# Reordered context loads, experts' pieces split by VectorE and ScalarE, and the low half of Wq on VectorE

### What is the reference?

```python
x = x + xattn(layernorm(x), ctx, w_sim, b_sim, W_qv, b_qv)
#   Sim = h@w1 + ctx@w2 + (h*w3)@ctx.T + b;  A = softmax(Sim);  hq = A@ctx
#   hc = softmax(max(Sim)) @ h;  [h, hq, h*hq, h*hc] @ W_qv + b_qv
x = x + attn(layernorm(x), Wq, bq, Wk, bk, Wv, bv, Wo, bo)
#   rotary, causal softmax, @ Wo + bo
h = layernorm(x)
top = argmax(h @ gate_w);  score = sigmoid(max(h @ gate_w))
shared = (silu(h @ sh_gate) * (h @ sh_up)) @ sh_down
y[e] = (silu(h*score @ rt_gate[e]) * (h*score @ rt_up[e])) @ rt_down[e]
x = x + shared + y[top]
```

### What was edited?

Four things change. (1) In cross attention the queue's loop no longer sends the whole of W_qv before context pair 23: at steps q = 32 to 34 it sends pairs 23 to 25, at q = 35 pair 26, then the wait for the last score and a first part of W_qv, and one more part after each of pairs 27 to 29. (2) In the feed-forward part ScalarE makes the high half and VectorE the low half of every piece from the seventh on; GpSimd makes none of them. (3) The host lays the pieces out in the order of use, so that each partition's 8 KB of a piece lie together in memory; before, a partition's part was four rows of 2 KB. (4) VectorE makes the low half of Wq, after the halves of the weighted encoding and before the first sum of the following layer norm; GpSimd did so before.

```diff
--- before.py
+++ after.py
@@ -418,18 +418,17 @@
             sp.dma_start(m.c[:, C_HEAD:], d["consts"][:, C_HEAD:]).then_inc(consts_loaded, 16)
             for q in range(SLOTS):
                 load_ctx(q)
-            for q in range(SLOTS, PAIRS + 10):
+            for q in range(SLOTS, PAIRS + 9):
 
                 if q < PAIRS:
                     load_ctxT(q)
-                if q == PAIRS:
+                if SLOTS <= q - 9:
+                    load_ctx(q - 9)
+                if q == PAIRS + 3:
                     sp.wait_ge(scored, TILES)
-                    sp.dma_start(m.w1[:, :, :], d["W_qv"][0]).then_inc(w14_loaded, 16)
-                    sp.dma_start(m.w4[:, :, :], d["W_qv"][3]).then_inc(w14_loaded, 16)
-                    sp.dma_start(m.w2[:, :, :], d["W_qv"][1]).then_inc(w23_loaded, 16)
-                    sp.dma_start(m.w3[:, :, :], d["W_qv"][2]).then_inc(w23_loaded, 16)
-                if SLOTS <= q - 9 < PAIRS:
-                    load_ctx(q - 9)
+                if PAIRS + 3 <= q < PAIRS + 7:
+                    k = (0, 3, 1, 2)[q - PAIRS - 3]
+                    sp.dma_start((m.w1, m.w2, m.w3, m.w4)[k][:, :, :], d["W_qv"][k]).then_inc(w14_loaded if k % 3 == 0 else w23_loaded, 16)
             sp.wait_ge(exped, TILES - 8)
             sp.dma_start(m.wkv[:, 0, :, :], d["Wk"].rearrange("(c p) n -> p c n", p=P)).then_inc(wkv_loaded, 16)
             sp.dma_start(m.wkv[:, 1, :, :], d["Wv"].rearrange("(c p) n -> p c n", p=P)).then_inc(wkv_loaded, 16)
@@ -738,8 +737,6 @@
                 lo(w3_hi, c + 1, m.w3l[:, c, :], m.w3[:, c, :], m.w3h[:, c, :]).then_inc(w3_lo, 1)
             for k in range(2):
                 lo(wkv_hi, k + 1, m.wkvl[:, k, :, :], m.wkv[:, k, :, :], m.wkvh[:, k, :, :])
-            for c in range(DC):
-                lo(wq_hi, c + 1, m.wql[:, c, :], m.wq[:, c, :], m.wqh[:, c, :])
 
         @block.vector
         def _(dve):
@@ -928,6 +925,9 @@
                 times_enc(c)
                 eh_rest(c - 1)
             eh_rest(DC - 1)
+            for c in range(DC):
+                dve.wait_ge(wq_hi, c + 1)
+                dve.tensor_tensor(m.wql[:, c, :], m.wq[:, c, :], m.wqh[:, c, :].bitcast(F32), ALU.subtract)
             for t in range(NT - 1):
                 ln.vector_sum(dve, t)
                 ln.vector_scale(dve, t)
@@ -935,21 +935,36 @@
                     ln.vector_lo(dve, t - 1)
 
 
+SHARED = -1
+
+
+def piece_order():
+    order = [(SHARED, name, half) for name, half in (
+        ("gate", 0), ("up", 0), ("gate", 1), ("up", 1), ("down", 0), ("down", 1))]
+    for e in range(E):
+        order += [(e, "gate", 0), (e, "up", 0), (e, "gate", 1), (e, "up", 1)]
+        if e:
+            order += [(e - 1, "down", 0), (e - 1, "down", 1)]
+    return order + [(E - 1, "down", 0), (E - 1, "down", 1)]
+
+
+def laid_pieces(arrays):
+
+    laid = []
+    for e, name, half in piece_order():
+        w = arrays["sh_" + name] if e == SHARED else arrays["rt_" + name][e]
+        w = w[half * 4 * P:(half + 1) * 4 * P] if name == "down" else w[:, half * 512:(half + 1) * 512]
+        laid.append(w.reshape(4, P, 512).transpose(1, 0, 2))
+    return np.ascontiguousarray(np.stack(laid))
+
+
 class Pieces:
 
 
     SLOTS = 6
-    SHARED = -1
-
     def __init__(self, m, d, sem):
         self.m, self.d = m, d
...
+        self.order = piece_order()
         self.loaded = [sem(f"piece_loaded{k}") for k in range(self.SLOTS)]
         self.hi_made = [sem(f"piece_hi_made{k}") for k in range(self.SLOTS)]
         self.lo_made = [sem(f"piece_lo_made{k}") for k in range(self.SLOTS)]
@@ -958,13 +973,7 @@
         return self.order.index((e, name, half))
 
     def load(self, sp, n):
-        e, name, half = self.order[n]
-        w = self.d["sh_" + name] if e == self.SHARED else self.d["rt_" + name][e]
-        if name == "down":
-            w = w[half * 4 * P:(half + 1) * 4 * P, :].rearrange("(c p) n -> p c n", p=P)
-        else:
-            w = w[:, half * 512:(half + 1) * 512].rearrange("(c p) n -> p c n", p=P)
-        sp.dma_start(self.m.piece[n % self.SLOTS][0][:, :, :], w).then_inc(self.loaded[n % self.SLOTS], 16)
+        sp.dma_start(self.m.piece[n % self.SLOTS][0][:, :, :], self.d["pieces"][n]).then_inc(self.loaded[n % self.SLOTS], 16)
 
     def raw_loaded(self, eng, n):
         eng.wait_ge(self.loaded[n % self.SLOTS], 16 * (n // self.SLOTS + 1))
@@ -973,10 +982,6 @@
     def scalar_hi(self, act, n):
         raw, hi = self.raw_loaded(act, n)
         act.activation(hi[:, :, :], raw[:, :, :], ACT.Copy).then_inc(self.hi_made[n % self.SLOTS], 4)
-
-    def vector_hi(self, dve, n):
-        raw, hi = self.raw_loaded(dve, n)
-        dve.tensor_copy(hi[:, :, :], raw[:, :, :]).then_inc(self.hi_made[n % self.SLOTS], 4)
 
     def pool_hi(self, pool, n, zeros):
         raw, hi = self.raw_loaded(pool, n)
@@ -1428,8 +1433,6 @@
     first_used = sem("first_of_pair_used")
     pieces = s.pieces
     count = len(pieces.order)
-    BY_POOL = 3
-    BY_VECTOR = 6
     ps = m.ps
     ident = m.const(C_IDENT, P)
     HALF = INNER // 2
...
@@ -1478,8 +1481,6 @@
                 if n == 2 * pieces.SLOTS - 1:
                     split_tokens(0)
                     split_tokens(1)
-                if n % BY_POOL == BY_POOL - 1:
-                    pieces.lo(pool, n)
                 for e in range(2, E):
 
                     if n == pieces.number(e - 1, "gate", 0) + 4:
...
@@ -1674,8 +1675,7 @@
 
             def split(before, end):
                 for n in range(before, min(end, count)):
-                    if n % BY_VECTOR:
-                        pieces.scalar_hi(act, n)
+                    pieces.scalar_hi(act, n)
 
 
             s.ln2.scalar_keep(act, NT - 2)
@@ -1790,10 +1790,7 @@
 
             def split(before, end):
                 for n in range(before, min(end, count)):
-                    if n % BY_VECTOR == 0:
-                        pieces.vector_hi(dve, n)
-                    if n % BY_POOL != BY_POOL - 1:
-                        pieces.lo(dve, n)
+                    pieces.lo(dve, n)
 
             def select(half):
                 if half:
@@ -2053,6 +2050,9 @@
     nc = bacc.Bacc("TRN2", target_bir_lowering=False, num_devices=1)
     arrays = {_NAMES[k]: np.ascontiguousarray(v) for k, v in inputs.items()}
     arrays["consts"] = constants()
+    arrays["pieces"] = laid_pieces(arrays)
+    for name in ("sh_gate", "sh_up", "sh_down"):
+        del arrays[name]
     ctx = arrays["ctx"].reshape(PAIRS, 2 * P, D)
     arrays["ctx"] = np.ascontiguousarray(ctx.reshape(PAIRS, 2, P, D).transpose(0, 2, 1, 3))
     arrays["ctxT"] = np.ascontiguousarray(ctx.reshape(PAIRS, 2 * P, DC, P).transpose(0, 3, 2, 1))
```

More of the change, by code:

```diff
@@ L1449, in _ @@
                     sp.wait_ge(first_used, before // 2 + 1)
-                elif e == pieces.SHARED:
+                elif e == SHARED:
                     sp.wait_ge(sh_out if name == "down" else sh_in, 4 * (half + 1) if name == "up" else NT)
@@ L1492, in shared_part @@
                 for name, bank in (("gate", k % 2), ("up", 2 + k % 2)):
-                    n = pieces.number(pieces.SHARED, name, k // 4)
+                    n = pieces.number(SHARED, name, k // 4)
                     hi, lo = pieces.wait(pe, n)
@@ L1565, in _ @@
             for half in range(2):
-                n = pieces.number(pieces.SHARED, "down", half)
+                n = pieces.number(SHARED, "down", half)
                 hi, lo = pieces.wait(pe, n)
```

### What did one profiled run look like?

The page is one execution under the profiler, slowest core; times in us unless marked ns, Lnnn a source line. Parts: engine busy times, 40 slices in busy tenths (PEclk is TensorE's granted clock), DMA queues, the critical chain, the costliest instruction groups (busy, mean ns, idle before and its releaser), DMA issues. The chain is left out here.

```text
span 891.0 us, 10858 instructions
## 1 busy us (share of the span) xinstructions
PE 805.4 (90%) x3894; PEld 667.5 (75%) x3894; DVE 561.9 (63%) x772; ACT 415.6 (47%) x707; POOL 449.3 (50%) x277
## 2 busy tenths in 40 slices
PE   4999999999999949999885688999999898897987
PEld 3878888888888838777764588977888676686865
DVE  5325444544454428974499988643583769999792
ACT  5446554555455427653445455522141255564550
POOL 1655444654476416966367991160012256587552
PEclk9999999999999979999998799999999999899999
DMA  8333232322232062320203100200221658796761
GB/s 319 95 96 95 95 95 95 95 95 94 95 95 71 1 259 74 117 95 1 95 1 141 48 1 1 96 1 1 95 95 47 236 197 283 270 351 220 267 204 47
DMA packets 43524, 104.27 MB, mean 117 GB/s; under 512 B 3024, under 2 KB 4304, under 8 KB 42960
## 3 DMA queue, kind: packets, MB, share of 16 engines
q1 hardware_dynamic: 43472, 103.59, 34.2%
HBM read 102.53 MB, written 1.05 MB: 116 GB/s over the span
## 5 line engine op out<-in xcount | busy, mean ns | idle before, releaser
L989 POOL TENSOR_TENSOR piece_lo<-piece,piece_hi 128x2048 fp32r<-128x2048 f32 x22 | 110.2, 5010 | 153.4 <-ACT piece_hi L975 152.9
L755 DVE TENSOR_TENSOR partial_max<-partial_max,banks 128x512 f32<-128x512 f32 x60 | 41.2, 687 | 147.5 <-PE banks L459 147.5
L684 POOL TENSOR_TENSOR ctx_lo<-ctx,ctx_hi 128x512 fp32r<-128x512 f32 x64 | 84.5, 1320 | 88.2 <-ACT ctx_hi L570 88.0
L684 POOL TENSOR_TENSOR ctxT_lo<-ctxT,ctxT_hi 128x512 fp32r<-128x512 f32 x64 | 82.8, 1294 | 89.5 <-ACT ctxT_hi L566 89.3
L989 DVE TENSOR_TENSOR piece_lo<-piece,piece_hi 128x2048 fp32r<-128x2048 f32 x32 | 112.1, 3523 | 6.2 <-ACT piece_hi L975 5.9
L457 PE MATMUL banks<-g_hi,ctxT_hi 128*128 128x512 f32 x256 | 100.6, 393 | 3.6 <-DVE g_lo L838 2.5
L502 PE MATMUL banks<-probsT_hi,ctx_hi 128*128 128x512 f32 x256 | 101.5, 396 | 0.4 <-issue 0.4
L503 PE MATMUL banks<-probsT_hi,ctx_lo 128*128 128x512 f32 x256 | 100.4, 392 | 0.0
L504 PE MATMUL banks<-probsT_lo,ctx_hi 128*128 128x512 f32 x256 | 100.2, 391 | 0.0
L459 PE MATMUL banks<-g_lo,ctxT_hi 128*128 128x512 f32 x256 | 100.1, 391 | 0.0
L458 PE MATMUL banks<-g_hi,ctxT_lo 128*128 128x512 f32 x256 | 100.1, 391 | 0.0
(11 more groups left out here) (253 smaller groups left out, 1938.6 us busy)
## 6 DMA issues: line engine op xcount, KB each, us to landing
ctxT<-in_ctxT SPq DMA_DIRECT2D x32, 512.0 KB, 3.6
ctx<-in_ctx SPq DMA_DIRECT2D x32, 512.0 KB, 3.3
piece<-in_rt_gate SPq DMA_DIRECT2D x16, 1024.0 KB, 5.1
piece<-in_rt_up SPq DMA_DIRECT2D x16, 1024.0 KB, 5.4
piece<-in_rt_down SPq DMA_DIRECT2D x16, 1024.0 KB, 5.2
w_qv<-in_W_qv SPq DMA_DIRECT2D x4, 1024.0 KB, 7.8
w_q<-in_Wq SPq DMA_DIRECT2D x1, 2048.0 KB, 8.0
w_o<-in_Wo SPq DMA_DIRECT2D x1, 2048.0 KB, 8.3
```

What stands on the lines that cost most here:

```text
L684: return pool.tensor_tensor(out, raw, hi.bitcast(F32), ALU.subtract)
L755: dve.tensor_tensor(part, part, ps[:, score_bank(n), :], ALU.max).then_inc(maxed, 1)
L989: eng.tensor_tensor(lo[:, :, :], raw[:, :, :], hi[:, :, :].bitcast(F32), ALU.subtract).then_inc(self.lo_made[n % self.SLOTS], 1)
```

### What were the times without the change?

| | before |
|---|---|
| device time, median of 3 runs (lowest to highest) | 894.79 us (892.88 to 895.5) |
| profiled execution: its own time, its span | 892.78 us, 891.0 us |
| TensorE busy (PE) | 805.4 us, 90% |
| VectorE busy (DVE) | 561.9 us, 63% |
| ScalarE busy (ACT) | 415.6 us, 47% |
| GpSimd busy (POOL) | 449.3 us, 50% |
| mean granted TensorE clock | 0.969 of full speed |
| DMA, share of 16 engines by the load queue | 34.2%, 103.59 MB |

### What was expected?

TensorE was taken to set the pace, with VectorE at 17.1 us an expert leaving little slack. 894.8 less 13 us in cross attention and 10 us in the experts gave 872 us, range 863 to 882.

### What happened to the run time?

Change in run time: -4.1%.

The kernel after takes 858.07 us (857.41 to 858.82, 4 runs) against 894.92 us before (892.88 to 895.5), a ratio of 0.9592 with a 95% interval of 0.9575 to 0.961: 36.9 us less, where 22.8 were forecast, and below the stated range. Its profiled execution has a span of 856.3 us against 891.0.

A forecast was written before the change was run, and what follows sets the result against it.

The forecast's parts named there:

- The late context pair: End of cross attention: sending pairs 23 to 25 ahead of the wait takes back TensorE's 12.0 us stand, 13 us with clock.
- The experts: Experts' stretch: an expert takes 18.9 us instead of 20.6, 1.7 less, over some six experts 10 us.
- VectorE alone would become the limit: Experts, the slower case: an expert takes 23.5 us, 20 us lost over seven, 902 us; chance of slower 0.02.
- GpSimd in VectorE's way: Experts: a VectorE subtraction takes 2.28 us undisturbed, 6.35 beside GpSimd's 4.6 us one; six need 17.1 with small operations.
- VectorE's casts: Experts: a VectorE cast beside GpSimd's subtraction was read at 5.60 us; no separate gain was given for it.
- A faster DMA from longer rows: Experts: laid-out pieces get near 397 GB/s of busy time from 356, 15.8 us for an expert's 6.3 MB, not 17.7.
- The low half of Wq on VectorE: Four 128x1024 subtractions, estimated 4.6 us, fall where VectorE waits for TensorE's products: 0 us.
- TensorE's clock: Cross attention: 1 us of lowered clock taken back with the 12.0 us stand; no clock term for the experts.

### Why the forecast had the direction right and the size wrong

The kernel went from 894.9 to 858.1 us, 36.9 us, where 872 us and 23 us were forecast. The main cause of the gain, 22.1 us of it, is the new split of the experts' pieces, which takes GpSimd's subtractions out of VectorE's way: with the split of before put back alone the kernel took 880.15 us. The other cause, 14.6 us, is the order of the context loads: with the old order alone it took 872.65 us.

- **The late context pair, forecast at 13 us: right.** Before, the queue sent 4 MB of W_qv ahead of context pair 23, ScalarE waited 15.1 us in one piece for that pair, and TensorE 12.0 us for the scores that ScalarE had not yet copied. After, neither wait is there; the end of cross attention comes 13.2 us earlier in the trace, and the old order alone costs 14.6 us. The parts of W_qv, sent later now, are waited for by nobody on TensorE's path.
- **The experts, forecast at 10 us: the step that failed.** The mechanism, less work for VectorE and no GpSimd beside it, was right; the term was mis-sized: the part gained 22 us. The forecast put an expert at 18.9 us after the change, adding 1.3 us to TensorE's 17.6 because VectorE, with 17.1 us of work, seemed to leave little slack. Measured, TensorE needs 17.29 and an expert takes exactly that. VectorE's near-full load costs nothing there: from 725 to 775 us it was busy 49.3 of the 50 us, and TensorE 50.0. The likely reason, not tested with fewer slots, is that the six slots of pieces let VectorE run ahead, so that it only has to keep up on average; even with a cast an expert added, 18.3 us of work, most experts kept their 17.3 us. (The 17.1 us of work was about right, though the 3.4 us in it are five small operations of 0.68 us and not four.) So the gain per expert was 3.3 us from 20.6 and not 1.7, and it came over seven intervals and not six. The 20.6 us of before, read from one stretch of 40 us, is near the mean, 17.3 + 24.3 / 7 = 20.8, but by luck.

  The stalls come unevenly: the seven intervals between the experts' results were 22.3, 23.7, 17.3, 32.4, 17.3, 23.2 and 11.7 us, and are 17.3, 17.3, 17.3, 25.5, 17.3, 17.3 and 11.7 after. Four of the seven lose 5 to 7 us, 24.3 in all, against the 10 forecast from 1.7 us over six experts; 2.0 are given back ahead of the first, where VectorE stands 5.6 us for a high half that ScalarE has not made. That VectorE alone would become the limit, the way to end slower that was feared (902 us), did not happen.
- **GpSimd in VectorE's way: right as a mechanism, and the larger part.** The forecast read it from one 6.35 us subtraction beside a 4.6 us one. The full price is in the averages: VectorE spent 112.1 us on 32 low halves and spends 111.6 on 48. With only the low halves back on GpSimd the kernel took 874.5 us, 16.4 more. That contention alone costs time, without late halves from GpSimd, shows in a kernel where GpSimd did 14 unused subtractions of about 4 us and no piece depended on them: 888.4 us, 30.3 more. What share GpSimd's own late halves had before is not priced apart; TensorE waited 3.9 us for them and 11.5 for VectorE's. The Trainium skill, "SBUF — State Buffer", section "Who interferes with whom", says that a VectorE instruction with both inputs in SBUF contends with a GpSimd instruction that reads SBUF, and that one with at most one SBUF input, outside the 2-port performance modes, does not. The trace of the kernel with the unused subtractions agrees on both: VectorE's subtractions go from 4.5 us a pair to 7.1 and 8.0, while a multiplication with one input in PSUM keeps its 0.67 us in the middle of GpSimd's operation. But one SBUF input is not enough to be safe: VectorE's cast of a piece, which has one, took 5.60 us beside GpSimd's low half in the kernel before, and 1.2 us where GpSimd made none.
- **VectorE's casts: not priced in the forecast.** With them alone back the kernel took 867.0 us, 8.9 more for eight casts of 1.2 us. The two parts of the split alone cost 16.4 and 8.9, together 22.1, so they overlap by about 3 us.
- **A faster DMA from longer rows, forecast to go from 356 GB/s of busy time near to 397: right way, too large, and without effect.** The two figures came from different stages. In the same stage the rate per busy time is 357 GB/s with 2 KB rows and 376 with 8 KB ones, and the old layout alone took 859.1 us, 1.0 more, which the spread of the runs covers. At 17.29 us an expert, 6.3 MB need 364 GB/s, and the profile shows 365 and 368 in all, with the DMA engines busy nearly all the time (102.1% and 97.7%). So DMA did not limit the experts before, but it and VectorE are close behind TensorE now.
- **The low half of Wq on VectorE, forecast at no cost: right.** It took 7.27 us rather than the 4.6 estimated: GpSimd was making the low halves of Wk and Wv beside it until 397.75 us, and one of the four subtractions took 3.42 us where the shortest took 1.21. It still ended at 401.1 us, where VectorE then waited 1.35 us for TensorE's first product. No run took this part alone.
- **TensorE's clock, forecast at 1 us in cross attention and nothing in the experts: missed there.** While the experts stalled, the granted clock fell below full: it was 0.70 in 770 to 780 us, after ten in which TensorE was busy 6.7 us. From the first copy of an expert's result to the last it was 0.94 in the mean before and 1.00 after, and the same 564 instructions took 132.2 us of TensorE before and 122.9 after. These 9.4 us and 14.9 us less of standing still are the 24.3 us that this stretch gained.

### What carries over to other kernels?

Before giving GpSimd a share of VectorE's work, compare VectorE's total time on such operations with and without the share, not its busy time in isolation: here a third of the subtractions moved away and VectorE's time for the rest did not fall at all. When a stall is removed in a pipelined stage with some slots of lead, expect the time of the engine that is full, without a margin for the one that is nearly full: here an expert took TensorE's 17.29 us with VectorE 99% busy. Take the old time over the whole stage, since stalls come in some turns and not in others, and count what the lower clock cost as well as the waits. In a queue that works in order, look for the small load that stands behind a large one with a later condition.

### What did the runs show of the hardware?

- VectorE and GpSimd took turns by whole operations. In the kernel before, VectorE's cast of a piece started at 755.19 us, 0.10 us behind this low half of GpSimd, and ended at 760.79, 1.09 us behind its end; undisturbed it takes 1.2 us:

```profile
755.09 4.61 POOL L989 TENSOR_TENSOR piece_lo<-piece,piece_hi 128x2048 fp32r<-128x2048 f32 x1 [5.37 <-ACT piece_hi L975]
```

- GpSimd is held up as well: its copy of gathered tokens took 1.03 us at the shortest and 3.10 in the median before. With many small unused operations (0.93 us in the median, 3.07 at most) VectorE's longest subtraction of a piece was 3.35 us, with a few large ones 5.28; with the small ones it was GpSimd that came late (35.5 us of waits on its token halves).
- With 2 KB packets instead of 8 KB ones DMA moved 357 instead of 376 GB/s of its busy time, and 365 instead of 368 in all, where TensorE set the pace.
- A delay of VectorE that never reaches the pieces costs as much elsewhere: with 14 unused operations on GpSimd only 1.9 us of TensorE's waits were for pieces, and 12.4 for low halves of activations, which stand behind the pieces in VectorE's order.
